# A decoder layer on one core: the first row maxima from f32 queries and keys, and a finer table of places

### Which function is being tuned?

```python
x = x + self_attention(layernorm(x))          # B=4, N=512, D=128, 16 heads of 8, causal,
                                              # score + (-0.25 * log(i - j)) for i > j
x = x + cross_attention(layernorm(x), ctx)    # 77 context rows, 16 heads, a mask of 0/1
x = x + ffn(layernorm(x))                     # 8 routed experts (top 2 of sigmoid scores, width 64)
                                              # and a shared one of width 128, all SwiGLU
```

### Which lines change?

The maxima of the very first group of heads (four heads of batch 0) no longer use the stacks. ScalarE writes the f32 queries and keys to SBUF, ScalarE and VectorE make four copies of the keys that are zero outside one head (`of_head` is a 0/1 column per head), and TensorE takes f32 products of the whole queries with such a copy, in the order `FIRST_MAX`. In that group's scores the maxima come in by a second product, of a 0/1 matrix with mxT, instead of by rows sent into Qs, so the first row transfer is gone. The second group's stack is issued when the first group's has landed; GpSimd's first split of the maxima moves in among its clearing; the transposes of normalised rows begin tile by tile. A slot has eight steps instead of four, and all tables of places are rewritten for that; most entries keep their place in time, some move. Of these tables only PE's are shown.

```diff
+FIRST_MAX = [3, 7, 4, 8, 1, 5, 9, 6, 10, 2, 0]
...
-STEPS = 4
+STEPS = 8
...
-LAG = 4
+LAG = 8
...
-PE_AT = dict(values=(1, 2, 3), turn={0: (11, 0), 1: (2, 0), 2: (5, 0), 3: (8, 0)}, tail=(7, 3), front=(5, 1),
-             project=(5, 2), v=(6, 0), context=(4, 0), bias=(4, 2), context_kv=(4, 3), last=(0, 1), heads=(0, 3),
-             at=(1, 2), out=(2, 0), c_norm=(3, 2), c_queries=(4, 0), c_turn=(7, 1),
-             c_values=[(9, 1), (9, 3), (10, 1), (11, 1)], c_tail=[(11, 2), (11, 3)], e_in=(13, 0), logits=(13, 2),
-             e_turn=(14, 2), wt=[(15, 2), (16, 0), (16, 1), (16, 3)],
-             expert=[(14, 2), (15, 1), (15, 3), (16, 1), (16, 3)], y=[(16, 0), (16, 1), (16, 3), (17, 1), (17, 1)])
...
+PE_AT = dict(values=(1, 4, 6), turn={0: (11, 1), 1: (2, 0), 2: (5, 0), 3: (8, 0)}, tail=(7, 6), front=(5, 2),
+             project=(5, 4), v=(5, 7), context=(4, 0), bias=(4, 4), context_kv=(4, 6), last=(0, 2), heads=(0, 6),
+             at=(1, 4), out=(2, 0), c_norm=(3, 4), c_queries=(4, 0), c_turn=(7, 2),
+             c_values=[(8, 7), (9, 3), (9, 7), (10, 7)], c_tail=[(11, 1), (11, 3)], e_in=(12, 7), logits=(13, 4),
+             e_turn=(14, 7), wt=[(15, 4), (16, 0), (16, 2), (16, 6)],
+             expert=[(14, 4), (15, 2), (15, 6), (16, 2), (16, 6)], y=[(16, 0), (16, 2), (16, 6), (17, 2), (17, 2)])
...
-PE_TAIL = dict(last=(0, 1), heads=(0, 3), at=(1, 2), out=(2, 0), c_norm=(3, 1), c_queries=(3, 3), c_turn=(7, 0),
-               c_values=[(9, 0), (9, 2), (10, 0), (11, 0)], c_tail=[(11, 1), (11, 2)], e_in=(12, 3), logits=(13, 3),
-               e_turn=(15, 0), wt=[(16, 3), (17, 1), (17, 2), (18, 0)],
-               expert=[(13, 3), (14, 2), (15, 0), (15, 2), (16, 0)], y=[(17, 3), (18, 0), (18, 2), (18, 2), (19, 0)])
...
+PE_TAIL = dict(last=(0, 2), heads=(0, 6), at=(1, 4), out=(2, 0), c_norm=(3, 2), c_queries=(3, 4), c_turn=(7, 0),
+               c_values=[(8, 7), (9, 3), (9, 7), (10, 7)], c_tail=[(11, 2), (11, 4)], e_in=(12, 6), logits=(13, 6),
+               e_turn=(15, 0), wt=[(15, 6), (16, 2), (16, 4), (17, 0)],
+               expert=[(13, 6), (14, 4), (15, 0), (15, 4), (16, 0)], y=[(16, 6), (17, 0), (17, 4), (17, 4), (18, 0)])
...
-    return tiles[j:j + 1] if i % 3 < 2 else tiles if j == 0 else ()
+    if i % 3 < 2:
+        return tiles[j // 2:j // 2 + 1] if j % 2 == 0 else ()
+    return tiles if j == 0 else ()
...
+        k_first, qk_f = Ps[:, 0:4, :], Ps[:, 4:6, :]
+        of_head = sb("of_head", [P, H])
+        row_head = sb("row_head", [NPART * 4, 4], BF16)
...
+        def first_key_rows(eng, i):
+
+            eng.wait_ge(first_out[1][i], 16)
+            for s in range(NPART):
+                row = DK * (NPART * s + (i - s) % NPART)
+                hs = heads(*GROUPS[0])
+                eng.dma_start(Ks[row:row + DK, hs, :], k_scr[i].rearrange("(d h) t -> d h t", h=H)[:, hs, :])\
+                   .then_inc(group_in[0], 16)
...
-            def turn(ps, src):
+            def turn(ps, src, ready=None):
                 for t in range(NT):
+                    if ready:
+                        pe.wait_ge(*ready(t))
                     last = pe.transpose(ps[:, P * t:P * t + P], src(t), id_f[:, :])
                 return last
-                pe.wait_ge(s_xn, b + 1)
                 ps = use(m, ("xnT", b))
-                turn(ps, lambda t: xn[:, t, :]).then_inc(m_ready, 1)
+                turn(ps, lambda t: xn[:, t, :], lambda t: (s_xn, NT * b + t + 1)).then_inc(m_ready, 1)
...
+            def s_first_max(n):
+                qt, g0, k = MAX_TILES[n]
+                wd_ = P * (qt + 1)
+                pe.wait_ge(k_first_act, min(g0 + k, 2))
+                if g0 + k > 2:
+                    pe.wait_ge(k_first_dve, g0 + k - 2)
+                ps = use(m, ("max", 0, 0, n))
+                own = ps[:, 0:k * wd_].rearrange("p (h k) -> p h k", k=wd_)[:, :, wd_ - P:wd_]
+                mm(own, id_b[:, :], diag_b[:, 0:k, :], stop=False)
+                for i in range(k):
+                    ins = mm(ps[:, wd_ * i:wd_ * i + wd_], qk_f[:, 0, P * qt:P * qt + P], k_first[:, g0 + i, 0:wd_],
+                             start=False)
+                ins.then_inc(m_ready, 1)
...
-                if t % TPG == 0:
-                    pe.wait_ge(max_row, 16 * (NG * b + t // TPG + 1))
+                first = b == 0 and t < TPG
+                if t == 0 and first:
+                    pe.wait_ge(group_in[0], 16 * 2 * NPART * NPART)
+                    pe.wait_ge(m.freed(("turn", 0, 0)), m.emptied(("turn", 0, 0)))
+                elif t % TPG == 0:
+                    pe.wait_ge(max_row, 16 * (NG * b + t // TPG))
                 ps = use(sc, (b, t))
                 for g, kt, c in PIECES[t % TPG]:
                     h = head(half, e, g)
-                    last = mm(ps[:, c:c + N - P * kt], Ks[:, h, P * kt:P * kt + P], Qs[:, h, P * kt:N])
+                    to = ps[:, c:c + N - P * kt]
+                    if first:
+                        mm(to, Ks[0:KM, h, P * kt:P * kt + P], Qs[0:KM, h, P * kt:N], stop=False)
+                        last = mm(to, row_head[:, g:g + 1].broadcast_to([NPART * 4, P]), mxT[:, P * kt:N], start=False)
+                    else:
+                        last = mm(to, Ks[:, h, P * kt:P * kt + P], Qs[:, h, P * kt:N])
                 last.then_inc(m_ready, 1)
...
-            for n in range(NM):
-                s_max(0, 0, n)
+            for n in FIRST_MAX:
+                s_first_max(n)
             s_max_turn(0, 0)
...
+                first_key_rows(sp, NPART - 1)
+
             def group_stacks(grp):
-                for part in first_out[0] + first_out[1]:
-                    sp.wait_ge(part, 16)
+
+                sp.wait_ge(group_in[0], 16 * 2 * NPART * NPART)
                 hs = heads(*GROUPS[grp])
...
-                            if at_ == place and (grp or s < B - 1):
+                            if at_ == place and (s and grp or grp > 1 or not grp and s < B - 1):
...
+            sp.dma_start(dec[:, :, :], decay).then_inc(dec_in, 16)
...
-            sp.dma_start(dec[:, :, :], decay).then_inc(dec_in, 16)
-            s_max_rows(0, 0)
...
+            s_max_rows(0, 1)
...
-                for n in (NM - 2, NM - 1):
+                for n in (range(NM) if b or grp else FIRST_MAX)[-2:]:
...
-            pool.wait_ge(s_split, 4)
+            pool.wait_ge(k_first_dve, 2)
...
+            s_max_split(0, 0)
...
-            s_max_split(0, 0)
...
+            def first_queries_keys():
+                for i, name, part in ((0, "q", q_part), (1, "k", k_part)):
+                    key = (name, 0)
+                    act.wait_ge(m_ready, m.written(key))
+                    act.activation(qk_f[:, i, :], m.bank(key)[:, :], ACT.Identity, bias=bcol[:, i:i + 1])\
+                       .then_inc(m.freed(key), 1)
+                    act.wait_ge(m.freed(key), m.emptied(key))
+                    copy(part[:, 0, :], qk_f[:, i, :]).then_inc(s_p0, 1)
+
+            def first_heads():
+
+                act.wait_ge(heads_done, 1)
+                for g in range(2):
+                    h = head(*GROUPS[0], g)
+                    act.activation(k_first[:, g, :], qk_f[:, 1, :], ACT.Identity, scale=of_head[:, h:h + 1])\
+                       .then_inc(k_first_act, 1)
...
-                act.wait_ge(max_row, 16 * (NG * b + grp))
+                if b == 0 and grp == 1:
+
+                    act.wait_ge(m_ready, sc.written((0, TPG - 1)))
+                elif b or grp:
+                    act.wait_ge(max_row, 16 * (NG * b + grp - 1))
...
+                for i in range(NPART - 1):
+                    first_key_rows(act, i)
...
+            def first_front():
+                for i, part in ((0, q_part), (1, k_part)):
+                    dve.wait_ge(s_p0, i + 1)
+                    dve.tensor_tensor(qk_r[:, i, :], qk_f[:, i, :], part[:, 0, :], ALU.subtract).then_inc(first_rest, 1)
+                    dve.wait_ge(first_rest, i + 1)
+                    dve.tensor_copy(part[:, 1, :], qk_r[:, i, :]).then_inc(s_split, 1)
+                    dve.wait_ge(s_split, 2 * i + 1)
+                    dve.tensor_tensor(part[:, 2, :], qk_r[:, i, :], part[:, 1, :], ALU.subtract)\
+                       .then_inc(s_split, 1)
+
+            def first_heads():
+
+                for g in range(2, 4):
+                    h = head(*GROUPS[0], g)
+                    dve.tensor_scalar(k_first[:, g, :], qk_f[:, 1, :], of_head[:, h:h + 1], None, ALU.mult)\
+                       .then_inc(k_first_dve, 1)
...
+            dve.tensor_reduce(of_head[:, :], id_f[:, :].rearrange("p (d h) -> p h d", h=H), axis=AX_X, op=ALU.max)
+            dve.tensor_reduce(row_head[:, :], id_f[0:NPART * 4, 0:NPART * 4].rearrange("p (i g) -> p g i", g=4),
+                              axis=AX_X, op=ALU.max).then_inc(heads_done, 1)
...
-            dve.wait_ge(w_in, 32)
-            s_front(0)
+            first_front()
+            dve.wait_ge(heads_done, 1)
+            first_heads()
```

(103 more changed lines are left out.)

### What did one profiled run look like?

The page is one execution under the profiler, slowest core; times in us unless marked ns, Lnnn a source line. Parts: engine busy times, 40 slices in busy tenths (PEclk is TensorE's granted clock), DMA queues, the critical chain, the costliest instruction groups (busy, mean ns, idle before and its releaser), DMA issues.

```text
span 464.9 us, 6852 instructions
## 1 busy us (share of the span) xinstructions
PE 325.6 (70%) x2307; PEld 179.3 (39%) x2338; DVE 264.2 (57%) x650; ACT 196.6 (42%) x387; POOL 233.1 (50%) x316
## 2 busy tenths in 40 slices
PE   1347678178566798778787787778786746957596
PEld 1124334123332443344455333344453224544285
DVE  4356748156643963737759754567757043752376
ACT  3104545144461377344453575436224842404540
POOL 7465776667773466636354656564167641100110
PEclk9767979688986999958999899879989995996979
DMA  1495106505023610500054303100410000070000
GB/s 51 131 168 147 68 22 160 77 1 103 25 68 76 151 19 0 104 1 26 12 126 139 59 2 75 30 3 0 118 42 6 1 3 0 20 130 13 2 0 24
DMA packets 19845, 25.62 MB, mean 55 GB/s; under 512 B 2327, under 2 KB 18107, under 8 KB 18515
## 3 DMA queue, kind: packets, MB, share of 16 engines
q1 hardware_dynamic: 19019, 24.50, 23.7%
q10 hardware_dynamic: 792, 0.69, 0.5%
HBM read 18.65 MB, written 6.01 MB: 53 GB/s over the span
## 4 chain that ended last, share of the span: by engine, by line
PE 35%; DVE 18%; DMA 11%; issue 8%; POOL 8%; ACT 5%; SPq 1%; ACTq 0%; POOLq 0%; DVEq 0%
PE bank L416 31%; DVE mx L1358 5%; DMA Qx<-qx_scr 5%; POOL Ps L984 4%; DVE mxx L1472 3%; DMA Ks<-k_scr 2%; DMA qx_scr<-qx_part 2%; PE bank L505 1%; DMA Qx<-mxxT 1%; ACT xe L1167 1%; POOL rstdx L960 1%; ACT Ps L1135 1%; PE bank L466 1%; DVE statsx L1321 1%; ACT Px L1200 1%
## 5 line engine op out<-in xcount | busy, mean ns | idle before, releaser
L984 POOL TENSOR_TENSOR Ps<-Ps,dec 128x512 f32<-128x512 f32 x128 | 160.8, 1276 | 89.5 <-ACT Ps L1135 89.2
L1358 DVE TENSOR_REDUCE mx<-bank 128x1 f32<-128x384 f32 (+3 forms) x176 | 105.5, 635 | 75.9 <-PE bank L416 75.4
L1135 ACT ACTIVATE Ps<-bank 128x512 f32<-128x512 f32 x128 | 73.0, 596 | 80.1 <-PE bank L416 75.2
L416 PE MATMUL bank<-Ks,Qs 125*128 125x128 bf16 (+3 forms) x256 | 66.0, 331 | 9.0 <-DMA Ks<-k_scr 8.4
L416 PE MATMUL bank<-diag_b,id_b 128*128 128x128 bf16 (+2 forms) x170 | 44.5, 262 | 27.8 <-issue 11.9
L416 PE MATMUL bank<-Qs,Ks 128*128 128x384 bf16 (+3 forms) x240 | 54.0, 310 | 9.2 <-DVE Ps L1366 3.3
L416 PE MATMUL bank<-Ps,Vs 128*32 128x256 f32 (+3 forms) x512 | 51.0, 499 | 0.9 <-DVE Ps L1366 0.9
L416 PE MATMUL bank<-xeT,wgu_sb 128*128 128x512 f32 (+1 forms) x100 | 42.5, 559 | 8.0 <-DVE hm L1557 4.9
L416 PEld LDWEIGHTS bank<-diag_b,id_b 128*128 128x128 bf16 x176 | 18.4, 105 | 59.2 <-issue 27.6
L1366 DVE TENSOR_TENSOR Ps<-bank,dec 128x512 f32<-128x512 f32 x32 | 21.9, 685 | 32.7 <-ACT bank L1139 32.2
L1200 ACT ACTIVATE Px<-bank 77x512 f32<-77x512 f32 x64 | 34.6, 591 | 12.5 <-PE bank L416 12.1
(11 more groups left out here) (153 smaller groups left out, 457.1 us busy)
## 6 DMA issues: line engine op xcount, KB each, us to landing
Qs<-q_scr SPq DMA_DIRECT2D x21, 192.0 KB
Qx<-qx_scr SPq DMA_DIRECT2D x9, 384.0 KB
Ks<-k_scr SPq DMA_DIRECT2D x14, 128.0 KB
Ks<-k_scr SPq DMA_DIRECT2D x7, 192.0 KB
q_scr<-q_part SPq DMA_DIRECT2D x3, 384.0 KB, 2.5
k_scr<-k_part SPq DMA_DIRECT2D x3, 384.0 KB, 3.0
qx_scr<-qx_part SPq DMA_DIRECT2D x3, 384.0 KB, 2.5
Qx<-qx_scr SPq DMA_DIRECT2D x6, 192.0 KB
```

The source lines that it names most:

```text
L416: return pe.matmul(dst, lhsT, rhs, start=start, stop=stop, skip_group_check=True)
L984: pool.tensor_tensor(Ps[:, t % TPG, :], Ps[:, t % TPG, :], dec[:, kind_of(t), :], ALU.mult).then_inc(dec_pool, 1)
L1135: act.activation(Ps[:, t % TPG, :], sc.bank((b, t))[:, :], ACT.Exp, scale=SCALE)\
L1358: dve.tensor_reduce(mx[:, qt, g:g + k], m.bank(key)[:, 0:k * w_].rearrange("p (h k) -> p h k", k=w_), axis=AX_X, op=ALU.max, negate=True). ...
```

### How fast was the old version?

| | |
|---|---|
| median of 3 runs | 470.42 us (467.4 to 471.26) |
| profiled execution, its own time | 466.68 us |
| profiled execution, span | 464.9 us |
| mean granted TensorE clock | 0.875 of full speed |
| busy: PE, PEld | 325.6 us (70%), 179.3 us (39%) |
| busy: DVE, ACT, POOL | 264.2 us (57%), 196.6 us (42%), 233.1 us (50%) |

### Did it help?

| | before | after |
|---|---|---|
| median of 4 runs | 470.84 us (467.4 to 471.42) | 456.85 us (448.6 to 460.56) |
| profiled execution, its own time and span | 466.68 us, 464.9 us | 448.6 us, 446.8 us |
| granted TensorE clock, mean | 0.875 | 0.892 |

Timed again beside the experiments, the kernel took 455.41 us against 470.14, ratio 0.9596 (0.9496 to 0.9697).

What follows compares the result with a forecast made beforehand. Ahead of the first scores one chain and no engine was taken to bound the kernel, with the decay products pacing the work from 40 to 50 us. 470.4 - 9 + 2 - 3 = 460 us, range 449 to 468.

Steps and rivals of the forecast that it cites:

- The start, by its own steps: Before the first scores: maxima from about 15.5 us, ending near 25.5 to 29, split near 28, scores about 30 instead of 39.
- 2 us had been taken off the 9: At the start: 2 us lost to the second group's later stack and a second product per piece in the first group.
- 11.7 us of idleness: Kernel before: TensorE ends projections at 14.3 us and touches the first maximum at 26.8, after 11.7 us idle.
- That is 9 us, all on the path: At the first scores: starting at about 30 us instead of 39 gains 9 us, all of it on the path.
- feared that clock for the f32 maxima: First group's f32 maxima: if the clock falls to 0.50, some part doubles and they end nearer 29 us than 25.5.
- The finer places at a gain of 3 us: Tables of places: eight steps instead of four gain 3 us, called the least certain term.
- the feared opposite: All four batches: badly ordered queue costs 4 us or more each, eats the start's gain, 476 us; slower given 0.09.

### Why the total was right and its terms were not

The change made the kernel 14 us faster by the medians (456.85 us against 470.84; ratio 0.9609, 0.9537 to 0.9681), and the forecast was 460 us. The parts, each tried alone against the kernel before (472.28 us beside them), gave 8.1 us for the new places (464.19), 5.8 for transposes that wait tile by tile (466.46) and, by the medians, 3.2 for the new start (469.09, with single executions from 461.56 to 469.77). That is 17.1 in sum, some 3 us more than the whole, with intervals of 4 us to either side for the places, 2 for the transposes and none for the start. With TensorE's clock kept up by products added in its idle time, the new start alone took 462.04 us and the whole change 444.73, so places and waits together were worth 17.3 us there. The main cause of the measured outcome is therefore the re-placed stages and the transposes that wait tile by tile, through all four batches, and not the new start that gave the change its name. In one execution of the whole change the start's lead was gone at the second row copy (50.3 us against 49.3), and the kernel still ended 6.3 us ahead (spans 458.6 and 464.9). (A row copy is ScalarE's copy of a group's row maxima to mxT; there are 16.)

- **The start, by its own steps.** The forecast was that maxima from single heads would begin at about 15.5 us and end between 25.5 and 29, that GpSimd's split would come near 28, and the first scores near 30 instead of 39. The first f32 product came at 16.5, the last one ended at 26.6, the split began at 27.5 and the first row copy ended at 29.6 instead of 36.6. The first score came at 32.05 instead of 39.85, because three tiles of the second group's maxima stand ahead of it and wait for that group's keys. For that later stack and for the second product per piece 2 us had been taken off the 9; the lead was 7.8 us at the first score and 5.5 at the next row copy (43.8 against 49.3), 6.5 with the clock kept up (42.8), so 2.5 to 3.5 us were lost of the 9. (The 11.7 us of idleness ahead of the first maximum in the kernel before began at 15.15, when its value projections ended, and not at 14.3; nothing hangs on that.)
- **"That is 9 us, all on the path": this step failed.** With the start alone, in a profiled execution of 469.77 us, the lead was 6 us at the first row copy and minus 2 at the second (51.6 against 49.3). TensorE's granted clock had fallen to 0.50 (1.2 of 2.4 GHz) while it did 0.4 us of work between 27.3 us and 31, and stayed there until past 53 us; every score of the first group ran at that clock. The forecast feared that clock for the f32 maxima, where it was 1.00, and did not look behind them. With five products that kept TensorE busy in that idle time, the clock stayed at 1.00 there, the start alone was worth 8.1 us (462.04 against 470.14; ratio 0.9799, 0.9713 to 0.9886) and the whole change 25.4 (444.73 against 470.14). What the same products would give the kernel before, whose clock is also at 0.50 from 35 to 41 us, was not tried. Without them, the clock came back at 33 us in one execution of the whole change and the second row copy came at 43.8; in another it stayed at 0.50 until after 54 us and the copy came at 50.3. The times were 448.6 and 460.4 us. The Trainium skill, "TensorE: Matmul & The Clock Gate", Part 1, "What's actually happening", describes the clock as half rate by default, with activity releasing it. The fall behind idle time and the rise at 33 us agree with that; the other execution, in which TensorE was busy 4.00 of every 4 us from 34 to 54 us and the clock still held at 0.50, does not, and there the measurement decides.
- **"The finer places at a gain of 3 us": mis-sized, 8.1 measured** (ratio 0.9836, 0.975 to 0.9921). It had been called the least certain term, and the feared opposite, a queue ordered badly in each batch, did not come. In one stretch, between the ninth and the tenth row copy, TensorE's wait for the normalised expert rows fell from 2.21 us to 0.31 and VectorE's wait for the expert logits from 6.19 to 1.83, and the stretch from 23.5 us to 18.9; some 3 us of that remain when profiles with the same granted clock are compared. Which entries of the tables do it stays open.
- **A term was missing.** Nothing was set down for the transposes that begin tile by tile. They stand in every batch, not only at the start, and alone gave 5.8 us (466.46 against 472.28). TensorE's listed waits for normalised rows fell from 21.5 us to 14.7, but in a pair of profiled executions that does not show the gain (466.68 and 468.24 us), so this cause is argued.

So 9 - 2 + 3 = 10 us was forecast and, from the parts alone, about 3 + 8 + 6 was found: that the time came out near was luck, as a term too large and two too small evened out. What stays open is why the clock came back at 33 us in one execution and after 54 in another of the same instructions, and why the two then drift a further 4 us apart behind the first 67 us.

### What carries over to other kernels?

Work that is moved ahead of a wait can leave TensorE idle just behind it, so look at the granted clock not only where the new work runs but in the idle time that follows; a handful of products that nobody reads, in time that is idle anyway, was worth 10.7 us here. Where a change has a title and a remainder (tables placed anew, a wait made finer), price the remainder from every stage that it touches. A total near the forecast shows little of its terms until each part has run alone.

### What did the runs show of the hardware?

- The same instructions had the clock back after 3 us at 0.50 in one execution (30 to 33 us) and after more than 20 us in another (from 32 until past 54), with TensorE busy in both. Eight executions of that program, on one core, lay between 448.6 and 460.6 us; with the idle time ahead of that stretch filled, four lay between 442.2 and 446.2.
- With f32 products back to back the granted clock was 1.00 in each microsecond from 17 to 26 us: the eleven tiles of maxima ended 10.1 us after they began (16.48 to 26.60), against an estimate of 9.6 from the 0.86 us that a product of 512 columns took in the profile before, and 1 us for the diagonals.
